# A scatter-merge on TensorE whose step offsets are loaded into registers four at a time, between the matmuls

**Profile.** The page is one execution under the profiler, slowest core; times in us unless marked ns, Lnnn a source line. Parts: engine busy times, 40 slices in busy tenths (PEclk is TensorE's granted clock), DMA queues, the critical chain, the costliest instruction groups (busy, mean ns, idle before and its releaser), DMA issues. The chain is left out here.

```text
span 7303.9 us, 101566 instructions
## 1 busy us (share of the span) xinstructions
PE 4661.8 (64%) x31722; PEld 4185.2 (57%) x31722; DVE 4508.0 (62%) x5720; ACT 1671.6 (23%) x2291; POOL 3809.9 (52%) x3348
## 2 busy tenths in 40 slices
PE   4665335760378785555555866666668784784797
PEld 2354334650377785555555866666658773674675
DVE  6998444226677786666667842222388783782457
ACT  0143112330134342222222421111134560000001
POOL 0198665770477204777771047777600006766766
PEclk9866668995699997666677987777789997997899
DMA  5298666769522474223233743343357893122009
GB/s 220 46 276 262 144 143 140 144 123 388 220 72 74 128 247 133 79 76 83 76 83 109 250 155 110 110 110 110 99 175 254 307 334 111 52 57 91 14 12 281
DMA packets 852130, 1076.51 MB, mean 147 GB/s; under 512 B 590703, under 2 KB 603396, under 8 KB 850636
## 3 DMA queue, kind: packets, MB, share of 16 engines
q1 hardware_dynamic: 548972, 794.54, 33.3%
q0 software_dynamic: 144256, 90.12, 8.4%
q10 hardware_dynamic: 158560, 187.31, 7.7%
HBM read 633.88 MB, written 444.06 MB: 148 GB/s over the span
## 5 line engine op out<-in xcount | busy, mean ns | idle before, releaser
L847 POOL DMA_INDIRECT gc_msgs<-t,src_rows x784 | 758.5, 967 | 1063.0 <-POOLq L147 773.0
L1926 PEld LDWEIGHTS gc_ring<-gc_msgs,gc_hot 128*128 128x128 f32 x4736 | 622.6, 208 | 311.5 <-issue 303.7
L1926 PE MATMUL gc_ring<-gc_msgs,gc_hot 128*128 x4736 | 648.9, 295 | 236.0 <-SPq L1885 235.1
L901 POOL DMA_INDIRECT acc<-de_sums,de_put x392 | 607.6, 1550 | 320.1 <-issue 161.4
L847 POOL DMA_INDIRECT at1s_ends<-x,src_rows x392 | 393.4, 1003 | 490.4 <-POOLq L147 371.1
L847 POOL DMA_INDIRECT at2s_ends<-h,src_rows x392 | 370.8, 946 | 530.9 <-POOLq L147 411.7
L1035 PE MATMUL de_ring<-de_win,de_pick 128*128 x2368 | 338.4, 303 | 274.7 <-DMA de_win<-t 274.6
L1035 PEld LDWEIGHTS de_ring<-de_win,de_pick 128*128 128x128 f32 x2368 | 318.1, 215 | 296.6 <-issue 292.0
L847 POOL DMA_INDIRECT at1s_ends<-x,dst_rows x392 | 419.7, 1071 | 119.5 <-issue 119.5
L847 POOL DMA_INDIRECT re_rows<-x,src_rows x392 | 408.0, 1041 | 125.6 <-issue 125.0
L1403 PE MATMUL re_psR<-w_rel,re_own 128*128 128x128 f32 x3136 | 398.9, 293 | 73.6 <-DVE re_own L1340 73.3
(11 more groups left out here) (472 smaller groups left out, 11651.9 us busy)
## 6 DMA issues: line engine op xcount, KB each, us to landing
rew_win<-x SPq DMA_DIRECT2D x74, 544.0 KB, 4.1
at1w_win<-g SPq DMA_DIRECT2D x74, 544.0 KB, 4.1
at2w_win<-g SPq DMA_DIRECT2D x74, 544.0 KB, 4.0
de_near<-same SPq DMA_DIRECT2D x74, 512.0 KB, 5.1
de_win<-t SPq DMA_DIRECT2D x74, 512.0 KB
x<-rew_win SPq DMA_DIRECT2D x74, 512.0 KB, 2.9
h<-at1w_win SPq DMA_DIRECT2D x74, 512.0 KB, 2.9
h<-at2w_win SPq DMA_DIRECT2D x74, 512.0 KB, 2.9
```

The costliest lines, as they stand in the source:

```text
L847: nc.gpsimd.indirect_dma_start(buf[:, t * width:(t + 1) * width], None, table, bass.IndirectOffsetOnAxis(ap=rows[:, t:t + 1], axis=0)).the ...
L901: nc.gpsimd.indirect_dma_start(g.acc0[j % SUMS], bass.IndirectOffsetOnAxis(ap=put[:, j:j + 1], axis=0), sums[:, j * D:(j + 1) * D], None, ...
L1926: done = nc.tensor.matmul(ring[:, bass.ds(to[n], SLOT)], hot[k][:, n, :], each_group(msgs[:, bass.ds(of[n], MID)], SLOT // MID), start=Fal ...
```

**Starting point.**

- median of 3 runs: 7303.48 us (7302.03 to 7307.78)
- profiled execution, time: 7305.76 us
- profiled execution, span: 7303.9 us
- merge `rew`, L1205 weight loads, first to last start: 2477.0 to 2803.4 us
- merge `at1w`, the same: 3944.2 to 4271.0 us
- merge `at2w`, the same: 5343.9 to 5671.5 us
- TensorE busy in each merge: about 283 us of 327
- granted TensorE clock in the merges: 0.99
- DMA share in the merges: 0.71

**Computes.**

```python
# relation layer
msg = transformed[etypes, src] * norm
out = jax.ops.segment_sum(msg, dst, num_segments=feat.shape[0])
...
# attention convolution, run twice
score = jnp.sum(q[dst] * ke, axis=-1) / jnp.sqrt(jnp.asarray(ke.shape[-1], x.dtype))
smax = jax.ops.segment_max(score, dst, num_segments=n_nodes)
a = jnp.exp(score - smax[dst])
denom = jax.ops.segment_sum(a, dst, num_segments=n_nodes)
alpha = a / denom[dst]
msg = alpha[:, None] * (v[src] + e)
out = jax.ops.segment_sum(msg, dst, num_segments=n_nodes)
```

**Change tried.** Before, TensorE's queue loads the 16 offsets of a block in one load ahead of the block's waits. After, they are held in four groups of four registers. The four groups of block 0 are loaded at the start. In each block, behind the four matmuls that use a group, that group's offsets for the next block are loaded. The matmuls, their order, the waits and everything on the other engines are the same.

```diff
+FEW = 4
...
             @block.tensor
             def _(pe):
+                def places(m, q):
+                    regs = [nc.tensor.alloc_register(f"{name}_step{m}_{q}_{n}") for n in range(FEW)]
+                    nc.tensor.load(regs, g.steps[m:m + 1, 2 * S + q * FEW:2 * S + (q + 1) * FEW])
+                    return [pe.snap(x, donate=True, min_val=0, max_val=(q * FEW + n) * SLOT) for n, x in enumerate(regs)]
+
+                at = [places(0, q) for q in range(S // FEW)]
                 for m in range(BLOCKS):
                     k = m % 2
-                    regs = [nc.tensor.alloc_register(f"{name}_step{m}_{n}") for n in range(S)]
-                    nc.tensor.load(regs, g.steps[m:m + 1, 2 * S:3 * S])
-                    at = [pe.snap(x, donate=True, min_val=0, max_val=n * SLOT) for n, x in enumerate(regs)]
                     pe.wait_ge(copied, m + 1)
                     pe.wait_ge(zeroed, m + 1)
                     pe.wait_ge(hot_made, m + 1)
-                    for n in range(S):
-                        done = nc.tensor.matmul(ps[k][:, (S - 1 - n) * SLOT:S * SLOT][:, bass.ds(at[n], SLOT)], hot[k][:, n, :], local[k][:, bass.ds(at[n], SLOT)],
-                                                start=False, stop=(n == S - 1), skip_group_check=True)
+                    for q in range(S // FEW):
+                        for n in range(q * FEW, (q + 1) * FEW):
+                            slot = bass.ds(at[q][n % FEW], SLOT)
+                            done = nc.tensor.matmul(ps[k][:, (S - 1 - n) * SLOT:S * SLOT][:, slot], hot[k][:, n, :], local[k][:, slot],
+                                                    start=False, stop=(n == S - 1), skip_group_check=True)
+                        if m + 1 < BLOCKS:
+                            at[q] = places(m + 1, q)
                     done.then_inc(summed, 1)
```

**Predicted.** TensorE's sequencer was taken to bound the merge blocks: with loads at 3.0 us instead of 2.1, about 0.95 us more on 174 blocks, 165 us, nothing else moving. Forecast 7468 us, range 7290 to 7540.

**Effect.** Change in run time: +0.49%.

The changed kernel takes 7342.18 us (median of 8 runs, 7335.4 to 7352.68); the kernel before, run beside it, 7306.6 us (8 runs, 7302.03 to 7315.48). The ratio is 1.0049, with a 95% interval of 1.0038 to 1.0060: 36 us slower. 165 us had been forecast.

What follows compares the result with a forecast made beforehand.

Steps and rivals of the forecast that it cites:

- What sets the pace: In a merge block TensorE's sequencer ends last, well after VectorE's compare; loading 16 registers costs it about 2.1 us.
- A load holds the sequencer: In the merges, TensorE's sequencer can't go on past a register load, so a load's fixed part counts four times.
- the price of a load of four: On TensorE's sequencer in the merges: 0.45 + 3 x 0.1, about 0.75 us, so 3.0 us a block instead of 2.1.
- The fixed part: Cost of a load's first register, 0.45 us in the sum, read from VectorE's 0.56 us idle before L1247.
- The cost for each further register: Each register beyond a load's first: 0.06 to 0.1 us, from the diffusion merge's 16 registers in 1.3 us.
- The first blocks of the attention merges: The 24 blocks of each attention merge held by VectorE's scaling were to lose little and were left out.
- The other side: Loads don't hold the sequencer, or cost by register alone: 0.2-0.4 us less on 174 blocks, about 7255 us; faster 0.17.

**Why the prediction had the direction right and the size wrong.**

**What sets the pace: right.** The prediction named TensorE's sequencer as what ends last in a block of the 64-wide merges, not the array and not VectorE. In the kernel before, its register loads (1.84 us a block in the first attention merge) and the rest of its work (2.43 us) make up the whole period of 4.27 us, and over the last two thirds of each merge its records have no pause over 0.27 us. With the load cut from 16 registers to 4, the other steps using these again and the address operations 0.2 us a block shorter, the kernel took 7279.9 us against 7305.88; with the address operations that much shorter and a load nearly as long as before (1.74 us in the median, against 1.85), 7289.65 against 7305.07.

**A load holds the sequencer: right.** During a load of 0.70 us no address operation started; queued weight loads ran out and TensorE stood still. With sixteen groups of one register (15 loads in a block) the kernel took 8209.06 us against 7305.07, and a block 8.60 us.

**The main cause of the outcome** is therefore the number of loads: one load of 16 registers takes 1.10 us undisturbed, four loads of 4 take 4 x 0.34 = 1.36, and each of the three additional loads costs the sequencer some 0.07 us around it, 0.2 us in all (2.43 to 2.63 us of other work a block). Together that is 0.46 us a block. Shown by itself: with the load cut in four but left at the head of the block, the kernel took 7336.1 us, 1.0040 (1.0026 to 1.0054) times the time before; the whole change took 7342.18 us, 1.0049 (1.0038 to 1.0060). The changed code with one group of 16, which puts the load where it had been in the queue, took 1.0003 (0.9994 to 1.0013). Spreading the loads among the matmuls made no difference in the whole time that these runs can show, though it moved the loss from one merge to another.

**Why it was not more: a term the prediction did not separate.** In every block SyncE issues the load of a window of node rows (544 KB), and a register load under way in the 1.0 us that follows is stretched (0.82 us on average for four registers, 0.34 outside that time). The one long load was hit with 0.87 us a block in the relation merge and 0.74 in the attention merge (1.97 and 1.84, less 1.10). Of four short ones usually one is hit, with 0.47 and 0.58 in sum (1.83 and 1.94, less 1.36). Splitting gave 0.40 and 0.16 us of the 0.46 back. The period grew by 0.06 us in the relation merge and by 0.30 and 0.26 in the attention merges, so nearly all of the loss lies in the latter, 15 and 14 us, beside 4. How much of it comes back depends on where the loads happen to fall: with four loads at the head of the block each merge lost 10 us. That the stretch is tied to the window load is read from when it comes; no run took the window load away, and what in it delays a register load stays open.

**The step that failed: the price of a load of four.** The sum put it at 0.75 us, thus 3.0 us a block where 2.1 had been, and 0.95 us more on 174 blocks, 165 us. It measured 0.34 us in the median and 0.47 in the mean with its stretches, 1.83 to 1.94 us a block where 1.97 and 1.84 had been. Of the 0.9 us more in loads that was forecast, then, the relation merge had 0.14 less and the first attention merge 0.10 more; most of what the block did lose is the 0.2 us around the additional loads. Two readings made the price too large. The fixed part, 0.45 us, was taken from 0.56 us of idle VectorE before an addition; the load in that gap takes 0.31 us, and the rest is a wait, an address operation and the start of the addition:

```profile
L1243 DVEq TENSOR_LOAD <-places x74: 299/307/534, 2472.2 to 2803.9; - x74
```

The cost for each further register was put at 0.1 us, the upper of the two values considered. It fits 2.1 us for 16 registers in the busy merges, but 0.7 to 0.9 us of that is the stretch and not the load. The diffusion merge had shown 16 registers in 1.3 us, which gave the lower value, 0.06; undisturbed, four registers more cost 0.26 us. The trace had the durations of the loads themselves, under the line of the load. That the direction came out right was not luck, since the load did hold the sequencer and the sequencer did set the pace. But the margin was thin, 0.06 us a block in the relation merge.

**The first blocks of the attention merges: right.** The prediction left the first 24 blocks of each out of the sum, since VectorE's scaling holds them. In the first attention merge they took 4.76 us each before and after, in the second 4.74 and 4.78. The sequencer's pauses in them shrank from 1.1 us a block to 0.2: there the longer work took up slack.

**The other side: half right.** Had the loads not held the sequencer, TensorE was to run at its 3.8 us a block, and the time to be about 7255 us. The two do not agree: from the 4.48 us of the block that was read, 3.8 us would be 0.68 us less, or 118 us on 174 blocks, where 0.2 to 0.4 us less had been put down. With the loads cut to 0.37 us a block the period fell only to 4.07 us, because VectorE's compare, addition and copy come next: 3.70 us a block, and 0.4 us idle before the copy. What lies behind the sequencer is 0.2 us a block in that merge and 26 us in the kernel, and splitting loads does not reach it.

**What to carry to other kernels.**

Where offsets come from registers, add up the sequencer's own time for a block (loads plus about 0.15 us a step) and compare it with the engine's: loads that seem to run ahead of a busy engine can still set its pace. Whether they do is seen in the sequencer's records: here no two were more than 0.27 us apart. One large register load is cheaper than several small ones of the same size in sum, and spreading the small ones among the matmuls gained nothing over leaving them together (7342.18 us, against 7336.1). Before a price is derived from a gap between two instructions, look for the duration of the thing itself in the trace, and take its shortest and its usual value apart.

**What the runs showed of the hardware.**

- A register load from on-chip memory costs TensorE's sequencer 0.07 us plus 0.26 us for every four registers: 0.33, 0.59, 1.10 and 2.13 us at least for 4, 8, 16 and 32, and 0.30 us for one. Some 0.06 us of sequencer time comes on top of each (14 more loads a block raised its other work from 2.43 to 3.27 us).
- The sequencer does nothing else during a load: in one of 0.70 us no address operation started, while weight loads already queued went on for some 0.3 us.
- Four registers from words 33 to 36 of a row took 1.0 us at least, from words 32 to 35 0.33 us. Loads that start at a multiple of four words are three times as cheap here; that the start is the cause is inferred from these two kernels, which differ in nothing else of the load. A load of one register does not show it: from words 33 to 47 it took 0.29 us at least and 0.31 in the median.
- A register load under way in the 1.0 us after SyncE issues a DMA of 544 KB into SBUF took 0.82 us on average in place of 0.34 (four registers), and VectorE's register loads of one took 0.85 in place of 0.32. The issue of the store of 512 KB out of SBUF, 0.9 us earlier, had no such effect: loads under way at that time took their usual 0.34 us. Why is open.
- The sequencer ran up to 1.3 us ahead of TensorE in the kernel before (last address operation at 2599.9, last weight load of the block at 2601.2). The load of 16 that followed, 2.06 us, took all of this lead, and TensorE stood idle for 0.83 us.
